# A token stage fused with two layer norms: a centred table, vectors applied beside, loads on two queues

## The edit

The stages `tok`, `tok_norm` and `norm0` become one. The tables are loaded by ScalarE's queue; SP loads mask and ids first, then the LoRA inputs and constants, then the weights. The projection's bias and the fusing bias become rows of the table's products. VectorE subtracts each table row's sum from D times the row, so the first norm squares the product out of PSUM and has no mean. The gain is applied by ScalarE to a copy while the variance is taken; the beta goes into the second norm's centring as an offset, and GpSimd adds it to `h` afterwards. Every norm multiplies the deviations, broadcast over the stationary side, with the identity, instead of building diagonals. The merges of LoRA pieces are spread through the new stage, with the last one in `attn0`. The scales of the quantiser's first two pieces move into `attn0`, whose order of steps changes on PE, ScalarE and VectorE, and the clearing of `v_sb` moves to GpSimd.

```diff
     def variance(self, pe):
-        pe.wait_ge(self.s.squared, KD * (self.use + 1))
-        for t in range(QT):
-            for k in range(KD):
+        for k in range(KD):
+            pe.wait_ge(self.s.squared, KD * self.use + k + 1)
+            for t in range(QT):
...
-    def diagonal(self, act):
-        act.wait_ge(self.s.rstd_ready, self.use + 1)
+    def spread(self, pe):
+        pe.wait_ge(self.s.rstd_ready, self.use + 1)
         for t in range(QT):
-            op = act.activation(self.s.diag[:, t * P:(t + 1) * P], self.s.c["ident"][:, :], ACT.Copy, scale=self.s.rstd[:, t:t + 1])
-        op.then_inc(self.s.diag_ready, 1)
-
-    def spread(self, pe):
-        pe.wait_ge(self.s.diag_ready, self.use + 1)
-        pe.matmul(self.spread_ps, self.s.c["full"][:, :], self.s.diag[:, :], start=True, stop=True).then_inc(self.s.spread_ready, 1)
+            mm = pe.matmul(self.spread_ps[:, t * P:(t + 1) * P], self.s.rstd[:, t:t + 1].broadcast_to([P, P]), self.s.c["ident"][:, :],
+                           start=True, stop=True)
+        mm.then_inc(self.s.spread_ready, 1)
...
@@ attn0, PE @@
-        project(0, 0); project(1, 0); scores(0, 0); lora_product(0); project(0, 1); project_v(); scores(1, 0); turn_probs(0)
+        project(0, 0); project(1, 0); lora_product(0); scores(0, 0); project(0, 1); project_v(); project(1, 1); turn_probs(0)
...
@@ attn0, VectorE @@
-        dve.memset(v_sb[:, :, :, :], 0.0).then_inc(cleared, 1)
-        scales(2); levels(0); maxima(0, 0); maxima(0, 1); maxima(0, 2); lora_sum(0); maxima(0, 3); maxima(1, 0); scales(3)
-        maxima(1, 1); maxima(1, 2); maxima(1, 3); invert(0); lora_sum(1); levels(1); levels(2); divide(0); invert(1); levels(3)
-        levels(4); divide(1); levels(5); attend(0); attend(1)
+        lora_v(); lora_sum(0); maxima(0, 0); maxima(0, 1); maxima(0, 2); scales(0); maxima(0, 3); scales(1); maxima(1, 0)
+        maxima(1, 1); scales(2); levels(0); lora_sum(1); maxima(1, 2); invert(0); levels(1); maxima(1, 3); scales(3); divide(0)
+        invert(1); levels(2); levels(3); levels(4); divide(1); levels(5); attend(0); attend(1)
...
@@ tokens_normed, the new stage @@
+    @ph.scalar
+    def _(act):
+        act.dma_start(fus_proj[:, :, :], fus[:, KD:2 * KD, :]).then_inc(got_proj, 16)
+        act.dma_start(proj_t[:, :, :], dram["proj_t"]).then_inc(got_proj, 16)
+        act.dma_start(fus_emb[:, :, :], fus[:, 0:KD, :]).then_inc(got_emb, 16)
+        act.dma_start(emb_t[:, :, :], dram["emb_t"]).then_inc(got_emb, 16)
+        act.dma_start(projected[PROJ:PROJ + 1, :], dram["fus_b"].unsqueeze(0)).then_inc(got_pca, 16)
+        act.dma_start(pca_t[:, :], dram["pca_t"]).then_inc(got_pca, 16)
...
+        first.square(act, ready=lambda k: (fused, k + 1), scale=1.0 / D)
+        act.wait_ge(gain_ready, 1)
+        for k in range(KD):
+            act.activation(tokens(h, k), out_ps[:, k, 0:S], ACT.Copy, scale=low_gain[:, k:k + 1]).then_inc(gained, 1)
+        second.square(act)
...
+        dve.tensor_reduce(row_sum[:, :], small_ps[0:ROWS, 1, 0:D], AX.X, ALU.add).then_inc(table_summed, 1)
+        dve.wait_ge(table_summed, 1)
+        dve.tensor_scalar(table[:, :], small_ps[0:ROWS, 1, 0:D], float(D), row_sum[:, 0:1], ALU.mult, ALU.subtract).then_inc(table_kept, 1)
...
+        first.keep_variance(dve)
+        dve.wait_ge(gained, KD)
+        first.scale(dve)
+        lora.sums(dve, [0])
+        dve.wait_ge(offset_ready, 1)
+        second.centre(dve)
+        lora.sums(dve, [1])
+        second.keep_variance(dve)
+        lora.sums(dve, [2])
+        second.scale(dve)
+        lora.sums(dve, [3])
...
+        keep_warm(pe, warm_ps, norms.c["full"], norms.c["full"][:, :], FILLERS)
+        pe.wait_ge(got_proj, 32)
...
+        pe.matmul(small_ps[0:ROWS, 1, 0:D], pca_t[:, :], projected[:, :], start=False, stop=True).then_inc(table_full, 1)
+        lora.products(pe, [0])
+        pe.wait_ge(table_kept, 1)
+        pe.wait_ge(windowed, 1)
+        for m in range(KD):
+            pe.matmul(out_ps[:, m, 0:S], table[:, m * P:(m + 1) * P], features[:, :], start=True, stop=True).then_inc(fused, 1)
+        pe.wait_ge(*consts_ready[0])
+        for k in range(KD):
+            mm = pe.matmul(small_ps[:, 0, D:D + 1], ones[:, :], beta[:, k:k + 1], start=(k == 0), stop=(k == KD - 1))
+        mm.then_inc(beta_summed, 1)
+        first.variance(pe)
+        lora.products(pe, [1])
+        first.spread(pe)
+        lora.products(pe, [2])
+        pe.wait_ge(norms.scaled, KD * (first.use + 1))
+        second.mean(pe)
+        lora.products(pe, [3])
+        second.variance(pe)
+        lora.products(pe, [4])
+        second.spread(pe)
```

More of the change, by code:

```diff
@@ L50 @@
 WARMING = (2, 2, 1)
+FILLERS = 10
 IN_COLS, OUT_COLS = KD * 3 * INNER, INNER // P * D
@@ new lines, in __init__ @@
+        (self.mean_ready, self.centred, self.squared, self.var_ready, self.var_kept, self.rstd_ready, self.spread_ready,
+         self.scaled, self.normed) = (ph.sem("norm_" + n) for n in self.SEMS)
+        self.uses = self.means = self.scalings = self.affines = 0
+class NormOf:
+    def __init__(self, shared, src, dst, mean_ps, spread_ps, gamma=None, beta=None, offset=None, centred=None, twice=False):
+        self.s, self.src, self.dst, self.gamma, self.beta, self.offset, self.twice = shared, src, dst, gamma, beta, offset, twice
+        self.centred = centred or dst
+        self.mean_ps, self.spread_ps = mean_ps, spread_ps
+        self.use, self.mean_use, self.affine_use = shared.uses, shared.means, shared.affines
+        shared.uses += 1
+        shared.means += centred is None
+        shared.affines += gamma is not None
@@ L253, in affine, with layer_norm @@
             act.wait_ge(self.s.scaled, KD * self.use + k + 1)
-            act.activation(self.affine_dst(k), self.dst(k), ACT.Identity, bias=self.beta[:, k:k + 1],
+            act.activation(self.dst(k), self.dst(k), ACT.Identity, bias=self.beta[:, k:k + 1],
                            scale=self.gamma[:, k:k + 1]).then_inc(self.s.normed, 1)
-def layer_norm(nc, name, after, norms, src, dst, gamma=None, beta=None, beside_pe=None, beside_dve=None, warming=(0, 0, 0), twice=False):
+def layer_norm(nc, name, after, norms, src, dst, gamma=None, beta=None, beside_dve=None, warming=(0, 0, 0), twice=False):
     ph = Stage(nc, name)
-    norm = norms.of(src, lambda k: tokens(dst, k), ph.psum("norm_ps", [P, BANK]), gamma=gamma, beta=beta, twice=twice)
+    norm_ps = ph.psum("norm_ps", [P, 2, BANK])
+    norm = NormOf(norms, src, lambda k: tokens(dst, k), norm_ps[:, 0, 0:S], norm_ps[:, 1, 0:S], gamma=gamma, beta=beta, twice=twice)
     warm_ps = ph.psum("warm_ps", [P, BANK]) if any(warming) else None
@@ L280, in _ @@
         norm.square(act)
-        norm.diagonal(act)
         norm.affine(act)
@@ L286, in _ @@
         begin(dve, after)
-        for i, step in enumerate((norm.centre, norm.keep_variance, None, norm.scale)):
-            if step is not None:
-                step(dve)
+        for i, step in enumerate((norm.centre, norm.keep_variance, norm.scale)):
+            step(dve)
             if beside_dve is not None:
@@ L1294, in tower_layers, with tokens_normed @@
     return ph
-def token_features(nc, after, dram, dst, consts_zero, prefetch):
-    ph = Stage(nc, "tok")
-    LOW_ROWS, ROWS = 32, 32 + V
+def tokens_normed(nc, name, dram, norms, lora, small_ps, h, dst, padded, expo, gain, beta, early, prefetch, consts_ready):
+    ph = Stage(nc, name)
+    LOW_ROWS, ROWS, PROJ = 32, 32 + V, PCA + 1
     ids, iota = ph.sb("ids", [ROWS, S], I32), ph.sb("iota", [ROWS, 1])
@@ new lines, in tokens_normed @@
+    primer, low_gain, offset, beta_mean = (ph.sb(n, [P, KD]) for n in ("primer", "low_gain", "offset", "beta_mean"))
+    out_ps = ph.psum("out_ps", [P, KD, BANK])
+    norm_ps = ph.psum("norm_ps", [P, BANK])
+    warm_ps = small_ps[:, 1, 0:P]
+    got_mask, got_ids, got_proj, got_emb, got_pca = (ph.sem("got_" + n) for n in ("mask", "ids", "proj", "emb", "pca"))
+    filled, primed, edged, padded_sem = (ph.sem(n) for n in ("filled", "primed", "edged", "padded"))
+    proj_full, proj_kept, table_full, table_summed, table_kept = (ph.sem(n) for n in ("proj_full", "proj_kept", "table_full", "table_summed", "table_kept"))
@@ new lines, in tokens_normed @@
+    masks, lengths, one_hot, windows, windowed = (ph.sem(n) for n in ("masks", "lengths", "one_hot", "windows", "windowed"))
+    fused, gained, gain_ready, beta_summed, beta_kept, offset_ready, restored = (
+        ph.sem(n) for n in ("fused", "gained", "gain_ready", "beta_summed", "beta_kept", "offset_ready", "restored"))
+    low = slice(LOW_ROWS, ROWS)
+    fus = dram["fus_w"].rearrange("(k p) n -> p k n", p=P)
+    first = NormOf(norms, None, lambda k: tokens(h, k), None, norm_ps[:, 0:S], centred=lambda k: out_ps[:, k, 0:S])
@@ L1328, in _ @@
+    second = NormOf(norms, h, lambda k: tokens(dst, k), norm_ps[:, S:2 * S], small_ps[:, 0, 0:S], offset=offset)
     @ph.sync
     def _(sp):
```

(117 more changed lines are left out.)

135 lines of the change are left out of this document (61 added, 74 removed).

## What the kernel has to compute

```python
token_embeds = emb[input_ids]                      # table of 28 rows
pca_feat = sliding_window(pca_lookup[input_ids], mask)   # window of 3
cont = pca_feat @ proj_w + proj_b
fused = concatenate([token_embeds, cont]) @ fus_w + fus_b
h = layernorm(fused) * ln_g + ln_b
h = h + attn0(layernorm(h))      # weights w + (a.T @ b.T)/16 (LoRA), 16 heads of 16
h = h + ffn0(layernorm(h))       # weights and activations quantised in blocks of 16
h = h + attn1(layernorm(h, gamma, beta))
h = h + tower(layernorm(h))      # 6 layers of local attention and feed-forward
```

## Baseline

| what | value |
|---|---|
| median time of the kernel | 588.69 us |
| time of the profiled execution | 588.3 us |
| span of its slowest core (core 1) | 586.5 us |
| spans of all cores | 582.5 to 586.5 us |
| busy: PE, VectorE, ScalarE, GpSimd | 548.7, 372.8, 321.7, 171.9 us |
| moved by DMA | 54.38 MB |
| granted TensorE clock, in windows of 0 to 85 us | 1.00 |

### Profiler output for the unedited kernel

One profiled execution on the slowest core, in us unless ns is written; L12 is line 12 of the kernel. 1 busy time (PEld: TensorE's weight loads), 2 busy tenths in 40 slices (PEclk: granted clock), 3 DMA queues, 4 the chain that ended last, 5 costly groups with the idle time before them and its releaser, 6 DMA issues.

```text
span 586.5 us, 11983 instructions; the slowest of 8 cores (582.5 to 586.5 us)
## 1 busy us (share of the span) xinstructions
PE 548.7 (94%) x4362; PEld 410.7 (70%) x4362; DVE 372.8 (64%) x1234; ACT 321.7 (55%) x972; POOL 171.9 (29%) x206
## 2 busy tenths in 40 slices
PE   6989779888999789999999999999999999999997
PEld 2568556575566545798579856996689658975796
DVE  3277774642654359835994589538963798269833
ACT  1227924202555326963687358844885379527962
POOL 1031340001000048313651257106711572137300
PEclk9999999997999899999999999999999999999999
DMA  6980000004400004180408140623145132604100
GB/s 144 310 287 9 2 1 0 2 0 144 144 2 0 1 8 166 29 288 8 154 20 272 45 154 19 232 84 127 47 133 183 40 134 78 231 1 154 38 1 19
DMA packets 17577, 54.38 MB, mean 93 GB/s; under 512 B 11191, under 2 KB 12991, under 8 KB 14959
## 3 DMA queue, kind: packets, MB, share of 16 engines
q1 hardware_dynamic: 17519, 53.62, 27.9%
HBM read 50.20 MB, written 0.26 MB: 86 GB/s over the span
## 4 chain that ended last, share of the span: by engine, by line
PE 85%; DVE 6%; ACT 5%; issue 2%; POOL 1%; DMA 1%; SPq 1%; DVEq 0%; POOLq 0%; ACTq 0%
PE lay_proj_ps L846 5%; PE lay_proj_ps L858 5%; PE lay_turn_ps L973 5%; PE lay_val_ps L919 4%; PE lay_score_ps L885 4%; PE lay_turn_ps L869 4%; PE lay_pt_ps L899 4%; PE lay_proj_ps L932 4%; PE lay_acc_ps L932 4%; PE lay_acc_ps L846 4%; PE lay_score_ps L846 3%; PE lay_acc_ps L981 3%; PE lay_proj_ps L973 3%; PE lay_proj_ps L981 3%; PE lay_pt_ps L858 2%; PE lay_score_ps L973 2%
## 5 line engine op out<-in xcount | busy, mean ns | idle before, releaser
L1236 POOL TENSOR_TENSOR lay_rnorm<-lay_rnorm,expo 128x8 f32<-128x8 f32 x48 | 86.0, 1791 | 4.0
L1039 ACT ACTIVATE lay_probs<-lay_probs,lay_neg_max 128x128 f32<-128x128 f32 x192 | 74.4, 395 | 1.7 <-DVE lay_neg_max L1111 1.7
L1111 DVE CUSTOM_DVE_ANT_0 lay_probs<-lay_score_ps,local_mask,lay_rnorm 128x128 f32<-128x128 f32 x192 | 54.8, 347 | 5.3 <-PE lay_score_ps L885 5.3
L1240 POOL TENSOR_TENSOR lay_qk<-lay_qk,lay_rnorm 128x256 f32<-128x256 f32 x48 | 32.0, 668 | 54.5 <-DVE lay_qk L1157 53.3
L232 POOL TENSOR_TENSOR tower_norm_rstd<-tower_norm_var,expo 128x2 f32<-128x2 f32 x5 | 3.9, 774 | 149.0 <-DVE tower_norm_var L227 102.5
L1135 DVE TENSOR_REDUCE lay_ssq<-lay_sq 128x8 f32<-128x512 f32 x48 | 32.6, 680 | 17.5 <-ACT lay_sq L1022 17.5
L1039 ACT ACTIVATION_READ_ACCUMULATOR lay_probs<-lay_probs,lay_neg_max 128x1 f32 x192 | 37.3, 194 | 0.0
L1250 POOL TENSOR_TENSOR lay_rstd<-lay_var,expo 128x1 f32<-128x1 f32 x12 | 6.6, 550 | 103.2 <-DVE lay_var L1172 103.2
L1119 DVE TENSOR_TENSOR lay_probs<-lay_probs,lay_inv_sum 128x512 f32<-128x512 f32 x48 | 34.3, 714 | 1.6
L869 PEld LDWEIGHTS lay_turn_ps<-ident,lay_qk 128*128 128x128 f32 x192 | 22.6, 140 | 16.9 <-issue 13.5
L846 PE MATMUL lay_proj_ps<-att,xr 128*128 128x512 f32 x72 | 33.9, 593 | 0.0
(11 more groups left out here) (276 smaller groups left out, 1336.0 us busy)
## 6 DMA issues: line engine op xcount, KB each, us to landing
att<-in_w SPq DMA_DIRECT2D x5, 3072.0 KB, 13.3
w_ff<-in_w_ff SPq DMA_DIRECT2D x6, 2176.0 KB, 8.6
att<-in_w SPq DMA_DIRECT2D x5, 1024.0 KB, 5.6
tower_l<-in_l_w SPq DMA_DIRECT2D x1, 4096.0 KB, 28.6
att<-in_w SPq DMA_DIRECT2D x1, 4096.0 KB, 15.9
lay_v_shift<-lay_v_sb SPq DMA_DIRECT2D x24, 128.0 KB, 2.3
tower_raw<-in_w_quant SPq DMA_DIRECT2D x1, 2240.0 KB, 17.5
tower_spare<-in_l_w SPq DMA_DIRECT2D x1, 1792.0 KB, 9.9
```

The source lines that it names most:

```text
L1039: act.activation(probs[:, b % SLOTS, u, j, :], probs[:, b % SLOTS, u, j, :], ACT.Exp, bias=neg_max[:, b % SLOTS, u, j:j + 1], scale=-1.0, ...
L1111: dve.tensor_tensor_reduce(probs[:, b % SLOTS, u, j, :], score_ps[:, j, u * P:(u + 1) * P], mask[:, t, :], rnorm[:, g, t, head:head + 1], ...
L1236: pool.tensor_tensor(rnorm[:, g, t, :], rnorm[:, g, t, :], expo[:, :], ALU.pow).then_inc(rnorm_ready.sem, 1)
```

## Measured

The kernel now needs 0.6% less time.

The changed kernel takes 585.8 us against 588.6 us, a ratio of 0.994 with an interval of 0.9919 to 0.9961: about 3.5 us faster by the ratio, where 8.4 us had been forecast.

A forecast was written before the change was run, and what follows sets the result against it. The prediction took the kernel as a serial chain of small steps up to the first attention, later mostly PE. Its sum was 12.2 - 5.3 + 1.5 = 8.4 us, so 580.3 us, range 576.0 to 585.5 us.

The forecast's parts named there:

- the first attention: Stage after the start: forecast 44 us against 38.7, giving 5.3 us back, with VectorE setting its end.
- the new start: Everything up to the first attention: forecast to let that attention start near 29.4 us, 12.2 us sooner.
- the later norms: Three norms after the first attention: each loses a diagonal of 0.70 us, forecast gain 0.5 us each, 1.5 in all.
- the two big terms of the sum: In the forecast's sum: 12.2 us won before the first attention and 5.3 us given back inside it.
- the one of the tables: In the start: last table's chain begins some 5.3 us sooner on its own queue; fused product ends 6.5 us sooner.
- its net gains: In the start's two norms: 4.6 us net in the first, 1.1 us in the second, after paying for LoRA pieces.
- The rival that was named: First attention: GpSimd's four scalings stretch VectorE's steps by 1.5 us or more; stage over 53 us, kernel 590; slower: 0.03.

## Review

### Why the prediction was wrong

**The outcome.** Forecast were 580.3 us with a range of 576.0 to 585.5; measured were 585.8 us, ratio 0.994. The main cause is that the first attention grew by 8.0 us (37.9 to 45.9 us, mean of the cores) and so took back all of the 6.6 us that the new start won. Against the forecast the start fell short by 5.6 us, the largest miss, and the attention cost 2.7 us more; the later norms, the wide attention and the quantised feed-forward gave 6.1 us where 1.5 had been forecast. The kernel is faster at all because of the small change to the norms: alone in the old kernel it gave 582.9 us, ratio 0.9916 (0.9898 to 0.9934). The best form of the whole change that was measured, with a better order in the attention, took 581.6 us, ratio 0.990 (0.9882 to 0.9917), hardly better than the norms alone. So that the kernel came out faster, held at 0.94, was in part luck: the two big terms of the sum cancelled, and the gain that is left was mostly not in it.

**The new start, forecast 12.2 us, measured 6.6 us.** The step that failed is the one of the tables: that their chain would begin 5.3 us sooner on a queue of its own and the fused product end 6.5 us sooner. The chain began 2.8 us sooner in the mean (6.8 against 9.6 us) and the product ended 2.0 us sooner (15.0 against 17.0 us). A second queue shortened the issuing, not the carrying: on the slowest core the 60 KB embedding table took 8.30 us from issue to landing (5.9 to 8.3 us over the cores), behind 0.5 MB of the same tables and beside weights of 1.8 MB issued 2.6 us later on the other queue. In the old kernel the ids (60 KB) and a LoRA input (80 KB) landed after 2.0 to 2.7 us and the mask (60 KB) after 2.3 to 4.7 us. The Trainium skill, page "DMA: Bandwidth & Descriptors", section "Issuing engines are not separate DMA queues", says that transfers from any engine run on the same 16 DMA engines and interleave; by that rule, the trace agrees. I had also taken the old times from the slowest core alone, where the last of these loads landed 1.2 us later than in the mean, the fused product ended 2.9 us later and the attention began 1.8 us later; and I counted six loads ahead of the last one, where the old queue had ten. From the fused product to the attention the gain was 4.6 us, against 5.7 forecast. The landings also differ from one execution to the next: in three further kernels with the same start the fused product ended at 13.2, 13.5 and 14.3 us, which makes the start's gain 7.5 to 8.5 us there, still well under 12.2. They differ from core to core too, so the attention begins between 30.2 and 36.0 us, before between 38.5 and 41.6 us, and the slowest core counts: the mean span fell by 4.7 us, that of the slowest by 2.5 us.

**LoRA products on TensorE.** These are the products of the LoRA merges that I spread through the start and priced only inside its net gains. They did cost waits in the start: with three of them taken from the chain it was 1.7 us shorter behind the fused product. But put at the very beginning they delayed the tables by more, and the attention began 2.3 us later. Left out of the forecast was the clock: TensorE was busy 10.00 of 10 us from 20 to 30 us and stayed at a granted 0.50 (1.2 GHz) all that time (slowest core); the warming products that the old second norm had were gone. Then the attention's first 32 matmuls took 5.2 to 6.6 us on every core, where five old cores had needed 3.84 us. With four warming products in TensorE's gaps, the first scores began 3.2 us sooner than in the same kernel without them (39.05 against 42.21 us), but the kernel as a whole was no faster for it (ratio 0.9953).

**The first attention, forecast 5.3 us back, measured 8.0 us.** That VectorE sets its end was right; what on VectorE sets it was wrong. I laid it to the two pieces of scales (work of the quantiser that VectorE does inside the attention) that now stand behind the first maxima. With these two moved into VectorE's idle start the stage shrank by only 0.8 us and the kernel kept its ratio (0.9935): ScalarE's exponentials then stood in the chain there. What had grown lies at the end: a third chunk of levels, quantiser work too, between the two divides, each of which hands TensorE the input of an output projection (9.57 us from divide to divide against 5.19, on every core), and a second output projection that takes 3.4 to 3.8 us instead of 2.05, at a granted 0.50 behind 4.1 to 5.4 us of idling, and is no longer hidden (4.97 against 3.53 us from the second divide to the next norm). These two make 5.8 us of the growth, the front the other 2.5 us. With the third chunk put ahead of the first divide as well as the scales moved, both stretches came back (5.79 and 3.53 us), and the kernel took 581.6 us. But of the 5.3 us won at the end 3.2 were paid again ahead of the first divide, so the place of the chunk is worth 1.9 us of the stage. I had read the new order of VectorE's list and counted its sum, but not what stood between the two results that TensorE waits for. The sum itself was about right: VectorE's busy time in the stage rose from 31.2 to 37.2 us (mean of the cores), and in the best order tried the stage is 5.6 us longer than before, near the 5.3 us forecast.

**The rival that was named.** It had GpSimd's multiplies stretch VectorE's steps until the stage takes over 53 us. The stretching is there: a step of 0.74 us takes 1.56 to 2.52 us beside a GpSimd multiply. The Trainium skill, page "SBUF — State Buffer", section "SBUF: two separate sides", calls the port pair of the two engines an exclusive lock; by that rule, the trace agrees. But chunks were stretched in the old kernel too, and the small steps of the scales escape (0.20 instead of 1.71 us). The six chunks in the stage took 15.3 us of VectorE instead of 13.6, the scales 9.2 instead of 4.6: the stretching is 1.7 us of VectorE's growth, the two more pieces of scales 4.7 us.

**The later norms, forecast 0.5 us each, measured 1.0 us each.** The mechanism was right, the size off: they gave 1.02, 1.08 and 1.03 us. I held that the warming products would fill the place of the diagonal; in the norm ahead of the quantised feed-forward the variance starts 0.3 us sooner after the norm's begin and the spread 0.9 us sooner, on every core. A consequence was missed altogether: TensorE's clock no longer falls around the norm before the wide attention, whose first 16 matmuls take 3.73 us on all cores instead of 5.3 to 5.6 us on seven of eight. That the norms' change brings this is shown by the kernel that has it alone; that the shorter wait does it is my reading, as the eighth old core had the same wait of 0.87 us and took 3.73 us too. The wide attention is 2.15 us shorter (2.4 us with the norms changed alone).

**What stays open.** In the best order tried the first attention still takes 43.2 us against 37.6. A lower clock at its first projection (5.3 to 6.7 us against 3.84) and two more pieces of scales on VectorE are there, but how the 5.6 us divide between them was not measured. Why the tables landed late stays open too: no run held the weights back or put the tables on a queue with nothing beside it. The weights alone can hardly be the reason, as the projection's table of 21 KB, issued 3.6 us ahead of them, already took 4.5 to 6.4 us. The 0.8 us of the quantised feed-forward was not followed up.

### What to carry to other kernels

When work is moved into a stage, count the engine's work (here 6.0 us more, and no order tried brought the stage back below 5.6 us more), and look also at what stands between two results that another engine waits for, which the sum does not tell. A stage in which time is won should be checked on every core and for the clock it hands to the next one: norms shorter by 1 us came with 2 us more in the wide attention behind them, and with TensorE idling some 5 us ahead of them instead of 1, matmuls that had taken 2.05 us took up to 3.8. Take the old times from all cores and not from the slowest alone. Test the small part of a mixed change alone: here it was worth at least as much as the whole.

### What the runs showed of the hardware that had not been expected

TensorE can be busy without a pause and stay at the lower clock: 10.00 us of 10 at a granted 0.50, in a stretch of products 16 rows deep, single columns and norm sums. With two products of 128 rows and 256 columns put ahead of it, a LoRA product went from 2.07 to 1.12 us.

The granted clock of a stretch ahead of the first recorded change is not to be trusted. The windows of the kernel before say 1.00 from the start on core 1, and the table ahead of the prediction repeats it, but four products of 256 columns take 2.07 us at 31.5 us and 1.13 us at 80.3 us. The lengths of like matmuls tell the level.

A small load on a queue of its own can land late when the other queue loads too: 60 KB took 5.9 to 8.3 us and 21 KB 4.5 to 6.4 us from issue to landing in the changed start, and between executions of the same start the mean of the fused product's end moved from 13.2 to 15.0 us.
